# A macaron block of local attention and MLP: the output projection by pairs of tiles, and the scale and shift of an MLP block at its end

## The edit

The output projection works on two tiles at once: ScalarE copies the normed output of a tile to a high part, GpSimd subtracts it for a low part, and TensorE takes three float32r products of 256 columns per half of the outputs and k, one half of the outputs in each step, two steps later than before. The weights `wo` are split once per layer, ahead of the first tile. The copies of q and k out of PSUM are left out: VectorE rotates straight from PSUM, and ScalarE squares after the rotation. GpSimd stages the next tile before it adds the rotated parts. The mask copy of every fourth tile moves from VectorE to ScalarE. In the MLP, the scale and shift of the next block goes behind the last chunk's high part.

```diff
@@ TensorE
                             if c < 2:
+                                pe.wait_ge(rot_done, W(4, t - 1, 2 * c + 2))
                                 pe.wait_ge(sq_done, W(1, t - 1, 1))
...
-                        pe.wait_ge(x_added, W(1, t - 1, 1))
+                        pe.wait_ge(x_added, W(1, t - 3, 1))
...
-                def project_out(t, r):
-                    pe.wait_ge(o_normed, W(1, t, 1))
-                    for c in range(KD):
-                        for k in range(4):
-                            last = mm(banks[:, 7, c * P:(c + 1) * P], wo_sb[:, k, c * P:(c + 1) * P], OT[:, k, :],
-                                      start=(k == 0), stop=(k == 3))
+                def project_out(t, c, pair):
+                    pe.wait_ge(o_low, W(1, t, 2))
+                    i = 0
+                    for k in range(4):
+                        for w, o in ((wo_hi, OT_hi), (wo_hi, OT_lo), (wo_lo, OT_hi)):
+                            last = mm(banks[:, 7, c * 2 * P:(c + 1) * 2 * P], w[:, k, c * P:(c + 1) * P], o[pair][:, :, k, :],
+                                      start=(i == 0), stop=(i == 11))
+                            i += 1
                     last.then_inc(wo_ready, 1)
...
-                    if de:
-                        project_out(s - 2, (r + 2) % 4)
+                    if de and (t0 is None or t0 >= 4):
+                        pe.wait_ge(o_normed, W(1, s - 2, 1))
+                        project_out(s - 4 - r % 2, r % 2, r // 2)
...
+                pe.wait_ge(wo_low, p + 1)
...
+                for c in range(KD):
+                    pe.wait_ge(x_added, W(1, NT - 4 + c, 1) + 1)
+                    project_out(NT - 2, c, 1)
@@ ScalarE
+                nc.scalar.activation(wo_hi, wo_sb, ACT.Copy).then_inc(wo_high, 1)
+                act.wait_ge(wq_low, p * 3 + 3)
...
-                        for c in range(2):
-                            act.wait_ge(qkv_ready, W(3, s, c + 1))
-                            if t0 != 0:
-                                act.wait_ge(rot_done, W(4, s - 1, 2 * c + 2))
-                            nc.scalar.activation(QR[:, c * INNER:(c + 1) * INNER], banks[:, c, :], ACT.Copy).then_inc(qk_raw, 1)
...
+                        act.wait_ge(rot_done, W(4, s, 4))
+                        if t0 != 0:
+                            act.wait_ge(ss_done, W(4, s - 1, 3))
+                        nc.scalar.activation(SQ..., banks[:, 0:2, :], ACT.Square).then_inc(sq_done, 1)
+                    if de:
+                        act.wait_ge(o_normed, W(1, s - 2, 1))
...
+                        nc.scalar.activation(OT_hi[r // 2 ^ 1][:, r % 2], OT, ACT.Copy).then_inc(o_high, 1)
...
-                        if c == 3 and ahead:
-                            affine(n + 1, False)
                     high(n, NC - 1, first)
+                    if ahead:
+                        affine(n + 1, False)
@@ VectorE
-                    dve.wait_ge(qk_raw, W(2, t, c + 1))
+                    dve.wait_ge(qkv_ready, W(3, t, c + 1))
...
-                    raw = QR[:, c * INNER:(c + 1) * INNER]
+                    raw = banks[:, c, :]
...
+                        if t0 != 2:
+                            dve.wait_ge(o_low, W(1, t2 - 1, 1))
                         tt(OT..., banks[:, 7, :], RT, ALU.mult).then_inc(o_normed, 1)
@@ GpSimd
+                    if de:
+                        wait_alone(pool, o_high, W(1, s - 2, 1))
+                        gt(OT_lo..., OT..., OT_hi..., ALU.subtract).then_inc(o_low, 1)
...
+                wait_alone(pool, wo_high, p + 1)
+                gt(wo_lo, wo_sb, wo_hi.bitcast(F32), ALU.subtract).then_inc(wo_low, 1)
```

More of the change, by code:

```diff
@@ L111, in macaron @@
             pass
+        OUTS = 2 * INNER
+        with nc.sbuf_tensor("outs", [P, 3, OUTS], F32R) as outs:
+            pass
         layer_space = ctx.enter_context(nc.sbuf_tensor("layer_space", [P, SHARED_BY_LAYER], F32))
@@ L159, in macaron @@
         T2 = cut.take(2 * INNER)
-        QR = cut.take(2 * INNER)
+        out_lo1 = placed("out_lo1", cut.at, OUTS)
+        cut.at += OUTS
+        OT_hi, OT_lo = ([z.rearrange("p (t k n) -> p t k n", t=2, n=P) for z in zs] for zs in ((outs[:, 0], outs[:, 1]), (outs[:, 2], out_lo1)))
         SQ = cut.take(2 * INNER)
@@ L181, in macaron @@
         RT = cut.take(INNER)
+        wo_hi, wo_lo = (placed(f"wo_{part}", cut.at + i * (INNER // P) * D, INNER // P * D).rearrange("p (k n) -> p k n", n=D)
+                        for i, part in enumerate(("hi", "lo")))
+        cut.at += 2 * (INNER // P) * D
         LOCAL = SPACE - SHARED_BY_LAYER
@@ L287, in macaron @@
         rot_done = sem("rot_done")
-        qk_raw = sem("qk_raw")
         sq_done = sem("sq_done")
@@ L311, in macaron @@
         o_normed = sem("o_normed")
+        wo_high = sem("wo_high")
+        wo_low = sem("wo_low")
+        o_high = sem("o_high")
+        o_low = sem("o_low")
         wo_ready = sem("wo_ready")
@@ L881, in step @@
                         turn_r(s - 2)
-                        values(s - 2, (r + 2) % 4, t0 == 2)
+                        values(s - 2, (r + 2) % 4, t0 is not None and t0 <= 4)
                     if bc:
                         scores(s - 1, de)
-                    if de:
-                        project_out(s - 2, (r + 2) % 4)
+                    if de and (t0 is None or t0 >= 4):
+                        pe.wait_ge(o_normed, W(1, s - 2, 1))
+                        project_out(s - 4 - r % 2, r % 2, r // 2)
                 pe.wait_ge(attn_w, p * 16 * 9 + 16 * 9)
                 pe.wait_ge(kv_zero, p * 2 + 2)
+                pe.wait_ge(wo_low, p + 1)
                 for s in range(4):
@@ L1211, in local @@
                         stage(0, 0)
+                nc.scalar.activation(wo_hi, wo_sb, ACT.Copy).then_inc(wo_high, 1)
+                act.wait_ge(wq_low, p * 3 + 3)
                 def step(s, r, a, bc, de, t0=None):
-                    if a:
-                        for c in range(2):
-                            act.wait_ge(qkv_ready, W(3, s, c + 1))
-                            if t0 != 0:
-                                act.wait_ge(rot_done, W(4, s - 1, 2 * c + 2))
-                            nc.scalar.activation(QR[:, c * INNER:(c + 1) * INNER], banks[:, c, :], ACT.Copy).then_inc(qk_raw, 1)
                     if de:
@@ L1232, in step @@
                     if a:
-                        if t0 != 0:
-                            act.wait_ge(ss_done, W(4, s - 1, 3))
-                        nc.scalar.activation(SQ.rearrange("p (b n) -> p b n", b=2), banks[:, 0:2, :], ACT.Square).then_inc(sq_done, 1)
                         act.wait_ge(qkv_ready, W(3, s, 3))
@@ L1239, in step @@
                             stage(s + 1, (r + 1) % 2)
+                        if bc and r == 1 and (t0 is None or t0 >= 4):
+                            off = C_FIRST - (C_FIRST - C_EVEN) * (((s - 1) % WPB + WPB - 1) // WPB)
+                            act.wait_ge(s_max, W(8, s - 2, 8))
+                            nc.scalar.activation(MC, const[:, ds(off, 2 * P)], ACT.Copy).then_inc(mask_set, 1)
+                        act.wait_ge(rot_done, W(4, s, 4))
+                        if t0 != 0:
+                            act.wait_ge(ss_done, W(4, s - 1, 3))
+                        nc.scalar.activation(SQ.rearrange("p (b n) -> p b n", b=2), banks[:, 0:2, :], ACT.Square).then_inc(sq_done, 1)
+                    if de:
+                        act.wait_ge(o_normed, W(1, s - 2, 1))
+                        if t0 is None or t0 >= 6:
+                            act.wait_ge(wo_ready, W(1, s - 4, 0))
+                        nc.scalar.activation(OT_hi[r // 2 ^ 1][:, r % 2], OT, ACT.Copy).then_inc(o_high, 1)
                     if bc:
@@ L1475, in rotate, with x_add @@
                        ALU.mult).then_inc(rot_done, 1)
+                def x_add(t, c):
+                    dve.wait_ge(wo_ready, W(1, t + c, 1))
+                    cols = ds(tok(t) + 1, 2 * P)
+                    tt(XB[:, c, cols], banks[:, 7, c * 2 * P:(c + 1) * 2 * P], XA[:, c, cols], ALU.add).then_inc(x_added, 1)
                 def step(s, r, a, bc, de, t0=None):
@@ L1502, in step @@
                         if r == 1 and t0 is None:
-                            off = C_FIRST - (C_FIRST - C_EVEN) * ((t1 % WPB + WPB - 1) // WPB)
-                            cp(MC, const[:, ds(off, 2 * P)]).then_inc(mask_set, 1)
                             dve.wait_ge(mask_set, p * (NT // 4 - 1) + t1 // 4)
@@ L1535, in step @@
                             nc.vector.tensor_scalar(SSc[:, cols], SS[:, cols], 1e-24, None, ALU.max).then_inc(ss_done, 1)
[L1536 to L1540, removed]
+                    if de and (t0 is None or t0 >= 4):
+                        x_add(s - 4 - r % 2, r % 2)
                 dve.wait_ge(attn_w, p * 16 * 9 + 16 * 9)
@@ L1557, in local @@
                 step(NT + 1, 1, False, False, True)
+                for c in range(KD):
+                    x_add(NT - 2, c)
```

(8 more changed lines are left out.)

## The program it belongs to

```python
h = shift_token(x)
q, k, v = jnp.split(h @ wqkv, 3, axis=-1)          # 8 heads of 64
q, k = l2norm(q) * qs, l2norm(k) * ksc
q, k = rotary_xpos(q, k)
o = local_attention(q, k, v)                       # windows of 128, each sees itself and the one before
x = x + o @ wo                                     # 512 -> 256: the output projection
h = shift_token(x)
h = (h - mean) / sqrt(var + 1e-5) * lg + lb        # the scale and shift
a, g = jnp.split(h @ w1 + b1, 2, axis=-1)
x = x + (a * gelu(g)) @ w2 + b2
```

## The kernel as it stood

| | |
|---|---|
| median of three runs | 4215.02 us (4212.32 to 4219.51) |
| profiled execution, its own time | 4210.16 us |
| its span in the profile | 4208.4 us |
| mean granted TensorE clock | 0.961 |
| TensorE matmul busy | 3831.9 us (91%) |
| VectorE busy | 2800.0 us (67%) |
| ScalarE busy | 2475.7 us (59%) |
| GpSimd busy | 1350.1 us (32%) |

### Its profile

The page is one execution under the profiler, slowest core; times in us unless marked ns, Lnnn a source line. Parts: engine busy times, 40 slices in busy tenths (PEclk is TensorE's granted clock), DMA queues, the critical chain, the costliest instruction groups (busy, mean ns, idle before and its releaser), DMA issues. The chain is left out here.

```text
span 4208.4 us, 81841 instructions
## 1 busy us (share of the span) xinstructions
PE 3831.9 (91%) x26448; PEld 2746.5 (65%) x26448; DVE 2800.0 (67%) x6360; ACT 2475.7 (59%) x4925; POOL 1350.1 (32%) x1202
## 2 busy tenths in 40 slices
PE   5999989899979768999999999969998898999797
PEld 4888867788867543444444444348887777888675
DVE  3788845688855537777777677248886457888554
ACT  2777744577754222666666666737776445777442
POOL 1555511355531122111111111025554104555211
PEclk8999999999989986999999999999999999999899
DMA  4000010000000100000000000020000100000002
GB/s 141 1 0 0 0 49 0 15 1 0 0 8 0 43 0 3 3 4 4 3 4 3 4 3 3 1 95 1 0 0 7 42 0 15 0 0 0 8 0 80
DMA packets 43297, 57.00 MB, mean 14 GB/s; under 512 B 19824, under 2 KB 35008, under 8 KB 42304
## 3 DMA queue, kind: packets, MB, share of 16 engines
q1 hardware_dynamic: 43072, 54.16, 3.8%
HBM read 39.98 MB, written 12.59 MB: 12 GB/s over the span
## 5 line engine op out<-in xcount | busy, mean ns | idle before, releaser
L1677 DVE TENSOR_REDUCE arena<-banks 128x1 f32<-128x512 f32 (+3 forms) x1280 | 719.1, 606 | 309.3 <-PE banks L1060 156.2
L1245 ACT ACTIVATE local_space<-local_space 128x256 f32<-128x256 f32 x1024 | 601.3, 589 | 363.3 <-DVE local_space L1525 363.3
L1372 ACT ACTIVATE arena<-banks 128x1024 f32<-128x1024 f32 (+3 forms) x640 | 553.8, 894 | 278.0 <-PE banks L1108 145.8
L1060 PE MATMUL banks<-arena 96*128 96x512 bf16 (+3 forms) x1280 | 426.1, 367 | 39.7 <-ACT arena L1358 19.5
L1767 POOL TENSOR_TENSOR local_space<-local_space 128x1024 f32<-128x1024 f32 x128 | 301.9, 2358 | 355.7 <-DVE local_space L1472 355.7
L801 PE MATMUL banks<-wq_hi,ht_hi 128*128 128x512 f32 x768 | 318.5, 415 | 60.5 <-POOL ht_lo L1760 60.5
L1060 PEld LDWEIGHTS banks<-arena 96*128 96x128 bf16 x1280 | 116.4, 98 | 364.6 <-DVE arena L1677 194.0
L1108 PE MATMUL banks<-arena 108*128 108x512 bf16 (+3 forms) x1280 | 351.9, 349 | 1.6 <-ACT arena L1372 1.2
L1773 POOL TENSOR_TENSOR local_space<-local_space,half_neg 128x8 f32<-128x8 f32 x128 | 211.0, 1648 | 394.6 <-DVE local_space L1535 380.3
L1590 DVE SCALAR_TENSOR_TENSOR local_space<-banks,layer_space,local_space 128x512 f32<-128x512 f32 (+1 forms) x192 | 143.9, 749 | 290.4 <-ACT local_space L1293 182.9
L1520 DVE CUSTOM_DVE_ANT_0 local_space<-banks,const 128x256 f32<-128x256 f32 x800 | 291.9, 421 | 45.6 <-PE banks L862 43.9
(11 more groups left out here) (164 smaller groups left out, 8192.3 us busy)
## 6 DMA issues: line engine op xcount, KB each, us to landing
resid<-XB SPq DMA_DIRECT2D x2, 4098.0 KB, 12.4
layer_space<-in_tables SPq DMA_DIRECT2D x4, 2048.0 KB, 15.7
layer_space<-in_L_ffn_wqkv SPq DMA_DIRECT2D x4, 1536.0 KB, 10.8
XB<-resid SPq DMA_DIRECT2D x12, 512.0 KB, 7.6
layer_space<-in_L_ffn_w SPq DMA_DIRECT2D x8, 640.0 KB
arena<-in_L_attn_x SPq DMA_DIRECT2D x8, 512.0 KB, 4.9
out<-arena SPq DMA_DIRECT2D x8, 512.0 KB, 3.0
XB<-resid SPq DMA_DIRECT2D x4, 513.0 KB, 5.7
```

The costliest lines, as they stand in the source:

```text
L1060: last = mm(bank[:, 0:w], QT[own][0:KS, h, (4 * qb + r) * P:(4 * qb + r + 1) * P], KTc[own][0:KS, h, kc * BLK:kc * BLK + w], start=True, s ...
L1245: nc.scalar.activation(S[:, h, :], S[:, h, :], ACT.Exp, bias=NMX[:, h:h + 1], scale=RN[:, rn, h:h + 1], accum_out=SUM[:, h:h + 1]).then_in ...
L1372: nc.scalar.activation(PR[:, t % 2, 2 * hp:2 * hp + 2, 0:w], banks[:, 2 * hp:2 * hp + 2, 0:w], ACT.Exp, scale=CSCALE).then_inc(e_done, 1)
L1677: nc.vector.reduce_max(MXP[qb % 2][:, r * HG + h, kc:kc + 1], banks[:, bank_of(kind, it), 0:w], AX.X).then_inc(s1_max, 1)
```

## Forecast, written ahead of the run

TensorE was taken to set the pace in attention, its instructions per tile counting almost one for one. The terms 47 + 10 + 8 - 16 = 49 us led from 4215 to 4166 us, range 4130 to 4205 us.

## On the chip

Faster: a run takes 2.5% less time than it did.

The changed kernel takes 4105.58 us (median of four runs, 4103.41 to 4109.85) against 4214.58 us before: ratio 0.9749, 95% interval 0.9730 to 0.9767. The profiled execution took 4109.85 us with a span of 4108.0 us.

A forecast was written before the change was run, and what follows sets the result against it.

The forecast's parts named there:

- The output projection: In attention, twelve half-width matmuls per tile make 1.44 us instead of 1.81, 0.37 us less; 47 us over 128 tiles.
- The estimate of 0.12 us per matmul: In the output projection, float32r matmuls of 512 columns start 0.234 us apart; half the columns take 0.12 us each.
- The MLP: TensorE waits 2.2 us in 80 for gated chunks' low parts, some 20 us; later scale and shift frees perhaps 8.
- The wait in every fourth tile: In attention, TensorE stands 0.72 us in one tile of about four; copies and mask copy moved, 19 us, 10 counted.
- GpSimd's chain: In attention, scores, sums of squares, GpSimd's power and scaled k have little slack once TensorE's step is shorter.
- the halving: Of the fourth tiles' 19 us only half, 10 us, is counted, since the scaled k chain has little slack.
- the slower case: In attention, PSUM reads and GpSimd's subtraction make scaled k 1 us late per tile: some 4290 us; slower has chance 0.11.
- The start and end of a layer: Each layer starts later, waiting for split output weights, and ends with two more projections: 4 us per layer, 16 us lost.

## Looking back

### Why the prediction was right in direction and too small

**The outcome has several causes, and each is shown.** The time fell by 109 us because TensorE, which sets the pace in the attention and in the MLP, lost work and, in the steady tiles and blocks, all its recorded waits. In the traces of before and after, the 28 steady tile intervals of a layer give 67 us over four layers and the MLP blocks 36 us; the starts, first tiles and ends of the layers together come out even. Each part put back alone into the changed kernel costs: the mask copy on VectorE 40 us, the scale and shift of the MLP after chunk 3 39 us, the copies of q and k 27 us, GpSimd's old order 26 us, the old output projection 24 us. These sum to 156 us, more than the 109 us gained, so the parts aren't independent. For the mask copy this is measured: moving it gains 21 us in the kernel before and 40 us in the changed one. Which of the others share a gain was not run. The forecast was 4166 us, with 4130 to 4205; the measured 4105.58 us lies below the range.

**The output projection: right, the exact figure with some luck.** The prediction took the 1.81 us of the projection per tile down by 0.37, 47 us over all 128 tiles. Steady tiles went from 13.02 to 12.65 us, 0.37, which is 41 us over the 112 steady intervals. The estimate of 0.12 us per matmul was a little low: the projection takes 1.53 us, 0.13 each, and the projection to q, k and v behind it, of which the prediction said nothing, gains another 0.09 (4.20 to 4.11 us). So 0.28 of the 0.37 us come from the projection itself.

**The MLP: the mechanism was right, the size failed, and this is a main error.** The prediction read from the trace that TensorE waits 2.2 us in 80 for the low parts of the gated chunks, some 20 us over the four MLPs, of which the later scale and shift would free perhaps 8. The traces show 36 us, and with only this part undone the kernel took 4144.33 us, 39 more. Two faults lie in that step. The 2.2 us were the recorded gaps, and successive matmuls overlap in the records, so a gap of 0.25 us stood for 0.41 us of lost time from start to start. And the share of 8 of 20 came from no row: all the waits were behind the four ScalarE instructions (2.84 us from 624.39 to the GELU at 627.23), and all went. The period of a block shows the whole gain: it went from 26.26 to 24.93 us. In the Trainium skill, "Perfetto Trace Analysis", the note ahead of the first section says that matmul busy time is a bad metric of how close a kernel is to roofline, because matmuls are pipelined; this trace agrees in that busy time hides a loss, with 0.73 us of gaps in the records of a block that lost 1.31 us.

**The wait in every fourth tile: halved without cause, and put on the wrong instruction.** The prediction put the wait in every fourth tile at 19 us, named the copies of q and k as its first reason and the mask copy second, and counted on 10 us for fear of GpSimd's chain (sums of squares, power, scaled k). The fourth tile went from 13.96 to 12.65 us: beside the 0.37 of all tiles that is 0.94 in 28 tiles, 26 us; the recorded wait of 0.72 us stood for these 0.94, the fault of the MLP once more. It was the mask copy: moved alone to ScalarE in the kernel before, with the copies of q and k in place, it took the fourth tile to 13.02 us and the time from 4209.8 to 4188.66 us. The copies held TensorE there only because the exponentials were already late; their removal pays in the shorter tile, where putting them back makes every tile 12.71 to 12.91 us. GpSimd's chain, the reason for the halving and for the slower case, does not end last in the steady tiles: the scaled k is there at 307.01 us, TensorE asks at 307.62, and no wait for it is recorded from 200 to 420 us. In the first layer TensorE does wait for it once, 0.57 us at 108.15, while the pipeline fills.

**The start and end of a layer: charged about rightly, and counted on one side only.** The prediction charged 16 us for the wait for the split weights and the two more projections. With the old projection put back alone, the start, first three tiles and end of a layer took 94.0 us instead of 99.6, 22 us over four layers, of which some 7 are the fallen clock at the end of the last layer: so the charge was about right, though it is paid at the ends more than at the starts (of the 4.4 us by which a layer starts later, 2.6 are hidden in the next two intervals). What failed is a gain of the same place that had no term at all: GpSimd stages the next tile before it adds the rotated parts, so its addition (2.34 us) no longer stands between the rotation of tile 0 and the projection of tile 1. Tile 1 still waits for that rotation, and with it for the scaling of the tables. With only that order undone the kernel took 4132.06 us, 26 more. Charge and gain nearly cancel: these stretches of a layer took 99.9 us before and 99.6 after. The line stood in the diff.

In the traces' accounts the MLP gave 28 us more than forecast (36 instead of 8), the fourth tiles 16 (26 instead of 10), and the starts and ends 17 (1 gained instead of 16 lost), while the projection gave 6 less (41 instead of 47). These 55 us lead from the 49 forecast to the 104 that the stretches sum to.

### What to carry to other kernels

What an overlapped engine loses at a wait is read from start to start against an undisturbed stretch, or from the period of the loop, not from the idle time in its records. When a change takes the last wait of an engine that sets the pace, take the whole wait unless a row shows what will end last in its place, and give each moved line of the diff a term, those that act only while the pipeline fills too. A small VectorE copy beside a long GpSimd instruction can be worth moving to ScalarE: look at whether their ends coincide.

### What the runs showed of the hardware

A VectorE instruction on SBUF can be held for as long as GpSimd is at an elementwise instruction. A copy of 128x256 took 1.55 us in the kernel before and 2.38 us where GpSimd's addition began just ahead of it, and ended 0.15 to 0.16 us after the addition each time; the same copy on ScalarE took 0.42 us. The scaling of the tables, one multiply of 128x4096 with two inputs in SBUF, took 4.41 us before and, in three of the four layers after, 6.56 us, where GpSimd splits the output weights beside it for 2.89 us. The timeline before:

```profile
93.17 4.41 DVE L1547 TENSOR_TENSOR layer_space<-layer_space 128x4096 f32<-128x4096 f32 x1
```

and after, in the first layer and in the last, where the split had ended at 3415.64 us, before the multiply began:

```profile
92.22 2.89 POOL L1824 TENSOR_TENSOR wo_lo<-layer_space,wo_hi 128x1024 fp32r<-128x1024 f32 x1 [1.53 <-ACT wo_hi L1236]
92.83 6.56 DVE L1580 TENSOR_TENSOR layer_space<-layer_space 128x4096 f32<-128x4096 f32 x1
...
3416.64 4.41 DVE L1580 TENSOR_TENSOR layer_space<-layer_space 128x4096 f32<-128x4096 f32 x1
```

In the first layer the two overlap for 2.28 us (92.83 to 95.11) and the multiply is 2.15 us longer: it got next to nothing done beside GpSimd. With nothing beside it the multiply took 4.41 us in the same kernel, and 4.41 or 4.42 us in all four layers of the changed kernel with the old projection put back, which splits no output weights. The Trainium skill, "GPSIMD Engine Reference", section "1. Specifications", lists GpSimd's SBUF interfaces as shared with VectorE, with contention for VectorE instructions in a 2-port mode or with two SBUF inputs. The trace agrees for the two-input multiply; which mode the copy ran in no run here shows.

The clock played a part in the first tiles: before, TensorE was idle for 6.09 us ahead of tile 1 of the first layer and the granted clock from 103 to 108 us was 0.50 (1.2 GHz), its matmuls 0.43 us apart; after, it was idle for 2.16 us, the clock from 103 to 107 us was 1.00 (2.4 GHz), and they are 0.23 us apart. How much of the 32 us by which the first three intervals got shorter is the clock, and how much the order alone, wasn't separated.
